# Routing weights moved ahead of the second layer for the last four experts of a small MoE block

## What was changed

The first four experts of stream 1 stay as they were, but their weights now come in one read for both images. For the last four, the weights of each image are read to all 128 partitions (CW2, two reads of two experts each). VectorE multiplies the Gelu's output with them (GW, 128x512), and the second layer works on GW and adds all four experts into bank 6. One more matmul, of 16 rows of routing weights with a block form of b2, puts the weighted b2 into that bank first. The pack of parameters grows by 128 columns for that block. GpSimd makes ten additions as before and one more; VectorE makes one pair sum and the last addition, which reads the bank. The hidden layers of steps 12 and 14 come after the second layers up to step 11.

```diff
--- before.py
+++ after.py
@@ -35,14 +35,14 @@
 BUSY = (5, 1)
 
 CW_ON_ACT = {0: 7, 1: 7, 2: 9, 3: 9}
-CHUNKS = (2, 2, 4)
-ON_POOL = 12
+BEFORE = 4
+ON_POOL = 10
 
 
 COLS_A = {"wt": 3 * QK, "bw_row": 3 * QK, "rv_row": 3 * QK, "rv_col": 3, "bw_col": 3, "bb_col": 3, "rm_col": 3,
           "gn_w_col": 1, "w_row": 3 * QK, "gn_w_row": QK, "gn_b_row": QK}
 COLS_B = {"pw": C, "bw_row": C, "rv_row": C, "rv_col": 1, "bw_col": 1, "bb_col": 1, "rm_col": 1,
-          "gate": PAIR * E, "b1": E, "gate_b": E, "b2": E}
+          "gate": PAIR * E, "b1": E, "gate_b": E, "b2": E, "b2_rows": PAIR * C}
 
 
 def spans(cols):
@@ -152,6 +152,8 @@
         cwR = sb("cwR", [PAIR * E, N])
         scratch = nc.dram_tensor("cw_rows", (PAIR, E, N), F32)
         XC = sb("XC", [P, N])
+        CW2 = sb("CW2", [P, PAIR, BEFORE, N])
+        GW = sb("GW", [P, BEFORE, TOK])
         half = sb("half", [P, STREAMS, GR, E])
         below = sb("below", [P, STREAMS, GR, E])
         above = sb("above", [P, STREAMS, GR, E])
@@ -172,8 +174,7 @@
         xc_mm sq_ok var_mm ln_ok r_ok xn_ok sumsq_ok vt_mm q_mm k_mm vt_ok mv_mm nvar_ok gln_ok rstd_ok shift_ok bias_ok
         q_ok k0_ok k1_ok s_mm nmax_ok exp_ok rden_ok rd_mm rd_ok pt_mm pt_act pt_dve pv_mm z1_ok half_ok z_ok th1_ok th2_ok y2_ok y1_ok
         prc_mm pru_mm sq20_ok xc1_ok sq21_ok var2_mm ln2_ok r2_ok tn_ok lg_mm lmax_ok lg_ok half_tanh below_ok above_ok ex_ok esum_ok rsum_ok prob_ok
-        diff0_ok diff1_ok beats_ok rank_ok cw_ok cwh_ok cwl_ok cwT_mm cwT_ok rows_out h_mm g_ok cwb_mm cw_act y_mm t_ok xr_ok sum0_ok sum1_ok pair_ok most_ok last_ok""".split()
-        names += [f"cw_spread{c}" for c in range(len(CHUNKS))]
+        diff0_ok diff1_ok beats_ok rank_ok cw_ok cwh_ok cwl_ok cwT_mm cwT_ok rows_out cw_spread cw2_spread0 cw2_spread1 gw_ok acc_mm pair10_ok h_mm g_ok cwb_mm cw_act y_mm t_ok xr_ok sum0_ok sum1_ok""".split()
         S = {n: sem(n) for n in names}
 
         block = ctx.enter_context(nc.Block())
@@ -201,7 +202,7 @@
 
             return banks[:, HB[n // 2], n % 2 * N:(n % 2 + 1) * N]
 
-        Y_AT = [2, 2, 3, 3, 6, 6, 7, 7, 2, 2, 3, 3, 6, 7, 4, 5]
+        Y_AT = [2, 2, 3, 3, 6, 6, 7, 7, 2, 2, 3, 3, 6, 6, 6, 6]
 
         def expert_out(n):
             right = n < 12 and n % 2
@@ -253,15 +254,16 @@
             sp.wait_ge(S["cwT_ok"], 2)
             sp.dma_start(scratch[:, :, :].rearrange("i e n -> (i e) n"), cwR[:, :]).then_inc(S["rows_out"], 16)
             sp.wait_ge(S["rows_out"], 16)
-            at = 0
-            for c, count in enumerate(CHUNKS):
-                for i in range(PAIR):
-                    sp.dma_start(CW[rows_of(i), 1, at:at + count, :].rearrange("p e n -> p (e n)"),
-                                 scratch[i, at:at + count, :].rearrange("e n -> (e n)").unsqueeze(0).broadcast_to(
-                                     [C, count * N])).then_inc(S[f"cw_spread{c}"], 16)
-                at += count
+            sp.dma_start(CW[:, 1, 0:E - BEFORE, :].rearrange("p e n -> p (e n)"),
+                         scratch[:, 0:E - BEFORE, :].rearrange("i e n -> i (e n)").unsqueeze(1).broadcast_to(
+                             [PAIR, C, (E - BEFORE) * N])).then_inc(S["cw_spread"], 16)
+            for h in range(2):
+                e = E - BEFORE + 2 * h
+                sp.dma_start(CW2[:, :, 2 * h:2 * h + 2, :].rearrange("p i e n -> p i (e n)"),
+                             scratch[:, e:e + 2, :].rearrange("i e n -> i (e n)").unsqueeze(0).broadcast_to(
+                                 [P, PAIR, 2 * N])).then_inc(S[f"cw2_spread{h}"], 16)
             for j in range(STREAMS):
-                sp.wait_ge(S[f"sum{j}_ok"], (E, ON_POOL - E + 1)[j])
+                sp.wait_ge(S[f"sum{j}_ok"], (E, 4)[j])
                 sp.dma_start(out[j], SUM[:, E * (j + 1) - 1, :]).then_inc(S[f"out{j}_done"], 16)
             for j in range(STREAMS):
                 sp.wait_ge(S[f"out{j}_done"], 16)
@@ -297,9 +299,9 @@
             pool.wait_ge(S["proj_ok"], 2)
             for n in range(ON_POOL):
                 add(pool, nc.gpsimd, n)
-            pool.wait_ge(S["t_ok"], ON_POOL + 2)
-            nc.gpsimd.tensor_tensor(SUM[:, ON_POOL, :], T[:, ON_POOL, :], T[:, ON_POOL + 1, :], ALU.add).then_inc(
-                S["pair_ok"], 1)
+            pool.wait_ge(S["pair10_ok"], 1)
+            pool.wait_ge(S["sum1_ok"], 2)
+            nc.gpsimd.tensor_tensor(SUM[:, 11, :], SUM[:, 10, :], SUM[:, 9, :], ALU.add).then_inc(S["sum1_ok"], 1)
 
         @block.scalar
         def _(act):
@@ -682,24 +684,27 @@
             by_expert(1)
 
             for n, (j, e) in enumerate(STEPS):
-                dve.wait_ge(S["y_mm"], n + 1 if n >= 12 else n // 2 * 2 + 2)
+                if n >= len(STEPS) - BEFORE:
+                    dve.wait_ge(S["g_ok"], n + 1)
+                    dve.wait_ge(S[f"cw2_spread{(n - 12) // 2}"], 16)
+                    nc.vector.tensor_tensor(GW[:, n - 12, :].rearrange("p (i n) -> p i n", i=PAIR),
+                                            G[:, n, :].rearrange("p (i n) -> p i n", i=PAIR), CW2[:, :, n - 12, :],
+                                            ALU.mult).then_inc(S["gw_ok"], 1)
+                    continue
+                dve.wait_ge(S["y_mm"], n // 2 * 2 + 2)
                 if j == 0:
                     weights_out(dve, n // 2)
                 else:
-                    chunk = [c for c in range(len(CHUNKS)) if sum(CHUNKS[:c + 1]) > e][0]
-                    dve.wait_ge(S[f"cw_spread{chunk}"], 16 * PAIR)
+                    dve.wait_ge(S["cw_spread"], 16)
                 nc.vector.scalar_tensor_tensor(T[:, n, :], expert_out(n), b("b2")[:, e:e + 1], CW[:, j, e, :], ALU.add,
                                                ALU.mult).then_inc(S["t_ok"], 1)
-
-            dve.wait_ge(S["sum1_ok"], ON_POOL - E)
-            dve.wait_ge(S["pair_ok"], 1)
-            nc.vector.tensor_tensor(SUM[:, n - 2, :], SUM[:, ON_POOL - 1, :], SUM[:, ON_POOL, :], ALU.add).then_inc(
-                S["most_ok"], 1)
-            dve.wait_ge(S["t_ok"], n + 1)
-            nc.vector.tensor_tensor(SUM[:, n - 1, :], T[:, n - 1, :], T[:, n, :], ALU.add).then_inc(S["last_ok"], 1)
-            dve.wait_ge(S["most_ok"], 1)
-            dve.wait_ge(S["last_ok"], 1)
-            nc.vector.tensor_tensor(SUM[:, n, :], SUM[:, n - 2, :], SUM[:, n - 1, :], ALU.add).then_inc(S["sum1_ok"], 1)
+                if n == 11:
+                    dve.wait_ge(S["t_ok"], 12)
+                    nc.vector.tensor_tensor(SUM[:, 10, :], T[:, 10, :], T[:, 11, :], ALU.add).then_inc(S["pair10_ok"], 1)
+
+            dve.wait_ge(S["sum1_ok"], 3)
+            dve.wait_ge(S["acc_mm"], 1)
+            nc.vector.tensor_tensor(SUM[:, n, :], expert_out(n), SUM[:, 11, :], ALU.add).then_inc(S["sum1_ok"], 1)
 
         @block.tensor
         def _(pe):
@@ -931,12 +936,27 @@
                 pe.wait_ge(S["g_ok"], 6 if n < 4 else n + 1)
                 if n in (4, 6):
                     weights_out(pe, n // 2)
-                if n in (8, 10, 12, 13):
-                    pe.wait_ge(S["t_ok"], {8: 2, 10: 4, 12: 6, 13: 8}[n])
+                if n in (8, 10):
+                    pe.wait_ge(S["t_ok"], n - 6)
                 for i in range(PAIR):
                     last = nc.tensor.matmul(expert_out(n)[rows_of(i), :], W2[:, e, :], G[:, n, i * N:(i + 1) * N], start=True,
                                             stop=True)
                 last.then_inc(S["y_mm"], 1)
+
+            def bias_of_weighted():
+                pe.wait_ge(S["cwT_ok"], 2)
+                pe.wait_ge(S["t_ok"], 6)
+                nc.tensor.matmul(bank[6][:, 0:N], b("b2_rows")[0:PAIR * E, :], cwR[:, :], start=True, stop=False,
+                                 skip_group_check=True)
+
+            def weighted(n):
+                j, e = STEPS[n]
+                pe.wait_ge(S["gw_ok"], n - 11)
+                for i in range(PAIR):
+                    last = nc.tensor.matmul(bank[6][rows_of(i), 0:N], W2[:, e, :], GW[:, n - 12, i * N:(i + 1) * N],
+                                            start=False, stop=(n == 15), skip_group_check=True)
+                if n == 15:
+                    last.then_inc(S["acc_mm"], 1)
 
             pe.wait_ge(S["pick_ok"], 1)
             def each(stage, *steps):
@@ -957,11 +977,10 @@
             each(second, 2, 3)
             each(weights, 2, 3)
             hidden(10)
-            each(second, 4, 5, 6, 7)
-            hidden(12)
-            each(second, 8, 9)
-            hidden(14)
-            each(second, 10, 11, 12, 13, 14, 15)
+            each(second, 4, 5, 6, 7, 8, 9, 10, 11)
+            each(hidden, 12, 14)
+            bias_of_weighted()
+            each(weighted, 12, 13, 14, 15)
 
 
 def lay_out(inputs):
@@ -997,11 +1016,15 @@
         "w_row": stacked(padded(f["qkv_w"].reshape(3, QK, QK).transpose(1, 0, 2).reshape(QK, 3 * QK))),
         "gn_w_row": rows(f["gn_w"]), "gn_b_row": rows(f["gn_b"]),
     }
+    b2_rows = np.zeros((P, PAIR * C), np.float32)
```

(3 more changed lines are left out.)

## The program it belongs to

```python
def _L0_ffn_ref(x, gate_w, gate_b, W1, b1, W2, b2):   # D, H, E = 64, 128, 8; 4*256 tokens
    logits = xf @ gate_w + gate_b
    probs = jax.nn.softmax(logits, axis=-1)
    top2_vals, top2_idx = jax.lax.top_k(probs, 2)
    cw = jnp.zeros((N, Ee)).at[jnp.arange(N)[:, None], top2_idx].add(top2_vals)

    def step(acc, params):
        w1, bb1, w2, bb2, we = params
        h = jax.nn.gelu(xf @ w1 + bb1, approximate=False)
        y = h @ w2 + bb2
        return (acc + we[:, None] * y, None)
...
t = t + _L0_ffn_ref(_ln_t(t), ...)
```

## Baseline

| | us |
|---|---|
| median of 3 runs | 51.93 (51.74 to 52.2) |
| the profiled execution | 52.16 |
| its span in the trace | 50.4 |
| PE busy | 41.9 (83% of the span) |
| VectorE (DVE) busy | 33.8 (67%) |
| ScalarE (ACT) busy | 31.3 (62%) |
| GpSimd (POOL) busy | 14.4 (29%) |

### One profiled run, no edit

How to read it: one execution, slowest core, us unless ns; L and a number is a source line. 1 busy time by engine, 2 the same in 40 slices (tenths; PEclk the granted TensorE clock), 3 DMA queues, 4 the chain that set the end, 5 groups by cost and what they waited for, 6 DMA issues and landing times.

```text
span 50.4 us, 911 instructions
## 1 busy us (share of the span) xinstructions
PE 41.9 (83%) x282; PEld 29.2 (58%) x282; DVE 33.8 (67%) x119; ACT 31.3 (62%) x73; POOL 14.4 (29%) x26
## 2 busy tenths in 40 slices
PE   3999958989694999999999998999999999990000
PEld 1997536876393678576687683574566556640000
DVE  2709825789998996755559989985923906349820
ACT  0904499894979593599596599999388083800000
POOL 4699000000003500000000000000588788878100
PEclk9999999999999999999999999999999999999999
DMA  0497830000000000000000000000003649800002
GB/s 0 80 279 203 301 153 8 0 0 0 0 0 0 6 0 0 0 13 6 0 0 0 0 0 0 0 0 0 13 0 141 197 115 262 204 30 0 0 11 93
DMA packets 1668, 2.67 MB, mean 53 GB/s; under 512 B 240, under 2 KB 1024, under 8 KB 1664
## 3 DMA queue, kind: packets, MB, share of 16 engines
q1 hardware_dynamic: 1520, 2.50, 17.2%
q10 hardware_dynamic: 144, 0.12, 0.7%
HBM read 2.34 MB, written 0.28 MB: 52 GB/s over the span
## 4 chain that ended last, share of the span: by engine, by line
PE 36%; DVE 25%; POOL 17%; issue 6%; ACT 6%; POOLq 2%; DVEq 0%
POOL SUM L235 17%; PE banks L709 5%; PE banks L799 4%; DVE nmax L539 4%; PE banks L717 4%; PE banks L729 3%; ACT PX L360 3%; PE banks L781 2%; PE banks L816 2%; DVE Q L497 2%; PE banks L892 2%; PE banks L807 2%; PE banks L937 2%; PE banks L824 2%; DVE XR L607 2%
## 5 line engine op out<-in xcount | busy, mean ns | idle before, releaser
L407 ACT ACTIVATE G<-banks,PB 128x512 f32<-128x512 f32 x16 | 9.8, 694 | 2.7 <-PE banks L892 2.7
L691 DVE SCALAR_TENSOR_TENSOR T<-banks,PB,CW 128x256 f32<-128x256 f32 x16 | 6.8, 474 | 4.8 <-PE banks L937 2.8
L892 PE MATMUL banks<-TN,W 64*128 64x256 f32 x64 | 8.5, 396 | 0.0
L937 PE MATMUL banks<-G,W 128*64 128x256 f32 x64 | 8.0, 387 | 0.0
L235 POOL TENSOR_TENSOR SUM<-T,SUM 128x256 f32<-128x256 f32 x10 | 7.3, 729 | 1.4
L892 PEld LDWEIGHTS banks<-TN,W 64*128 64x128 f32 x64 | 5.7, 186 | 1.9 <-issue 0.7
L235 POOL TENSOR_TENSOR SUM<-T,XR 128x256 f32<-128x256 f32 x2 | 1.5, 727 | 18.6 <-DVE T L691 18.6
L937 PEld LDWEIGHTS banks<-G,W 128*64 128x64 f32 x64 | 4.1, 136 | 2.9 <-issue 1.2
L360 ACT ACTIVATE PX<-banks,nmax 128x256 f32<-128x256 f32 x8 | 3.7, 472 | 1.0 <-DVE nmax L539 1.0
L293 POOL TENSOR_TENSOR pw_bd<-pw,own 128x256 f32<-128x256 f32 x1 | 0.6, 613 | 11.0 <-DVE pwc L528 11.0
L709 PE MATMUL banks<-const-float32-0.0 128*128 128x128 f32 x14 | 3.3, 390 | 0.0
(11 more groups left out here) (138 smaller groups left out, 79.3 us busy)
## 6 DMA issues: line engine op xcount, KB each, us to landing
W<-in_w SPq DMA_DIRECT2D x1, 512.0 KB, 5.3
CW<-cw_rows SPq DMA_DIRECT2D x4, 128.0 KB, 3.4
CW<-cw_rows SPq DMA_DIRECT2D x2, 256.0 KB, 4.6
X<-in_x SPq DMA_DIRECT2D x2, 128.0 KB, 2.7
W<-in_w SPq DMA_DIRECT2D x1, 256.0 KB, 5.5
out_y<-SUM SPq DMA_DIRECT2D x2, 128.0 KB, 2.1
PA<-in_pack_a ACTq DMA_DIRECT2D x1, 118.5 KB, 2.8
PB<-in_pack_b SPq DMA_DIRECT2D x1, 118.0 KB, 3.4
```

Source lines behind the costliest of these rows:

```text
L407: nc.scalar.activation(G[:, n, :].rearrange("p (i t) -> p i t", i=PAIR), hidden_out(n), ACT.Gelu, bias=b("b1")[:, e:e + 1]).then_inc(S["g_ ...
L691: nc.vector.scalar_tensor_tensor(T[:, n, :], expert_out(n), b("b2")[:, e:e + 1], CW[:, j, e, :], ALU.add, ALU.mult).then_inc(S["t_ok"], 1)
L892: last = nc.tensor.matmul(hidden_out(m)[:, i, :], W1[rows_of(i), STEPS[m][1], :], TN[rows_of(i), j, :], start=True, stop=True)
L937: last = nc.tensor.matmul(expert_out(n)[rows_of(i), :], W2[:, e, :], G[:, n, i * N:(i + 1) * N], start=True, stop=True)
```

## On the chip

The kernel now needs 18.2% more time.

The changed kernel takes 61.53 us (60.93 to 63.95, 4 runs) against 52.06 us before (51.74 to 52.22, 4 runs): a ratio of 1.182, with an interval of 1.173 to 1.191. The forecast was 51.2 us.

A forecast was written before the change was run, and what follows sets the result against it. Behind nearly pauseless TensorE, VectorE and the routing-weight reads were taken to decide the end. Gelu output at 43.3, products to 46.1, matmuls to 46.8 and last addition to 47.4, 0.8 us before 48.24, gave 51.2 us, range 50.6 to 52.1.

The forecast's parts named there:

- alone, from 36.73: First read of the routing weights, 512 KB: estimated at about 4.2 us, landing at 40.9, in time if by 41.1.
- a landing 5.3 us after issue: First read lands at 42.0, every product shifts by a microsecond, giving 52.2 us; slower by over 1% had chance 0.12.
- pieces of 2 KB flow slowly: Second and third read, in 2 KB pieces, flow slowly: alternative to the late first read; slower by over 1%: 0.12.
- the forecast of 0.8 us faster: End of the kernel: the last addition ends at 47.4 instead of 48.24; faster by over 1% had chance 0.58.
- the forecast's sum: Tail: second layers to 41.4, hidden 12 to 42.5, Gelu 43.3, products 46.1, matmuls 46.8, last addition 47.4.
- the sum has 8.5: Before the first product: Gelu output at 43.3, with T 8 to 11 and one addition (1.7 plus 0.43) made by then.
- had allowed 2.8 us for the four: Four VectorE products of 128x512 at about 0.68 each, after the Gelu output at 43.3, ending at 46.1.
- the forecast had allowed full speed: Last matmuls on TensorE: the last pair takes 0.5 us (1.95 over 4), with semaphores ending at 46.8.
- what decided the old end: Last 15 us: behind TensorE, VectorE and the routing-weight reads decide; last read releases four T operations at 45.16.
- the four products would cost 0.68 each: VectorE products of 128x512: each should cost about what the reduction of that width costs, 0.68 us.
- GpSimd's sum: GpSimd's work in the tail: ends earlier, near 45.1 us, and no longer counts.

## Looking back

### Why the prediction was wrong

**The main cause is the access pattern of one read, which the forecast costed by its bytes alone.** The change reads the weights of the first four experts of the second stream, for both images, in one transfer whose source is written as 2 x 64 rows. In the changed kernel it took 13.96 us from issue to landing; once the bulk of the other transfers was through, 0.13 of the sixteen DMA engines were busy (two of them), at 52 GB/s. VectorE waited 10.44 us for it. Made as two reads of 64 rows each, with the same bytes and all else kept, the kernel took 53.45 us instead of 61.53. Put alone into the kernel before, the pattern raised its time from 51.83 to 60.13 us (one execution). With 4 x 32 rows in the changed kernel the read took 11.24 us, the busy share after the other transfers had ended was 0.27, four engines, and the kernel took 60.33 us (one execution). In these runs the slowest dimension of the transfer decides how many engines work on it.

**The failed step.** The forecast said that the first read, "alone, from 36.73", takes about 4.2 us, from a 512 KB load at the start that took 5.3. That load has 128 rows as its slowest dimension; the source of this one has 2. The bytes were the same, but this read ran on two engines, and it took 13.96 us in place of 4.2. No rival in the forecast had the mechanism: the worst that it considered was a landing 5.3 us after issue. Its other worry was that pieces of 2 KB flow slowly. That was not borne out: with the first read split, the DMA engines moved 291 GB/s between 41 and 44 us, when these pieces were on their way.

**The order of the rest was right, and its sizes were short.** Had only the first read been split, the forecast of 0.8 us faster would still have missed: that kernel was 3.7% slower than the one before. In its profile, taken at full clock, 14.1 us pass from the transposed weights (cwR) to the end of the last addition, where the kernel before has 13.4 and the forecast's sum 12.6 (34.84 to 47.4). In the profile of the same kernel with half the bytes in its later reads they were 14.8. Three terms make the difference:

- The first reads: 1.4 us, the largest. Split, they let VectorE start 5.60 us after issue and not 4.2, and the first product starts 9.9 us after cwR where the sum has 8.5. It is not the doubled later reads: with half of their bytes left out it was still 5.29 us. In the kernel before, VectorE needed just 256 KB of them for its first two operations of that stream and started at 41.71 us, 4.98 after the first issue.
- VectorE and GpSimd hold each other up. A product of 128x512 takes 0.68 us, as forecast, but the second took 1.21 with an addition on GpSimd beside it (1.11 us there, 0.73 otherwise), and VectorE's pair sum took 0.74 instead of 0.42. With the addition on GpSimd moved away, all four products took 0.68 and 2.48 us together instead of 3.02. Little of this is beyond the sum, which had allowed 2.8 us for the four: 0.2 us. The Trainium skill, "SBUF — State Buffer", on SBUF's two separate sides, states that a VectorE operation with two inputs in SBUF and a GpSimd operation that reads SBUF exclude each other for a whole instruction; the 0.42 and 0.68 us operations that became 0.74 and 1.21 agree.
- TensorE's clock: up to 1.0 us. The last matmuls now wait for VectorE, where before they ran without a pause, and TensorE stands for 1.4 to 1.7 us between its last matmul of earlier work and the products. In the profiles of two of three kernels with the split read its granted clock fell to half (1.2 of 2.4 GHz) in the tail. In one of them the last twelve matmuls took 2.83 us, against 1.86 at full clock, and from the first product to the end of the last addition it took 5.24 us instead of 4.26, with the same 3.02 us of products; the forecast had allowed full speed. The wait does not explain the fall by itself: the kernel that kept the full clock in its profile had waited 1.73 us, and what decides it stays open. In the changed kernel itself TensorE stood for 10.17 us, and its sixteen took 3.96 us.

Two lines of work from the timeline of the kernel before, VectorE's start and GpSimd's additions:

```profile
36.65 5.96 POOL L235 TENSOR_TENSOR SUM<-T,SUM 128x256 f32<-128x256 f32 x7
...
41.71 0.88 DVE L691 SCALAR_TENSOR_TENSOR T<-banks,PB,CW 128x256 f32<-128x256 f32 x2 [1.36 <-DMA CW<-cw_rows]
...
43.44 2.48 POOL L235 TENSOR_TENSOR SUM<-T,SUM 128x256 f32<-128x256 f32 x3
```

The forecast named VectorE and the reads as what decided the old end. The trace has GpSimd beside them: from 35.78 to 46.84 us it made thirteen additions of 0.73 us with hardly a pause, and the chain of waits runs through them. The forecast was right that the four products would cost 0.68 each by themselves, and that GpSimd's sum, now eleven additions, would leave the path that sets the end: with the first read split it ends at 46.27 us, and the last product at 48.02.

### What to carry to other kernels

Before two transfers are merged into one, look at the slowest dimension of both sides: one read of 2 x 64 rows landed after 13.96 us, and as two reads of 64 rows the same bytes landed within 5.60, though that is one issue more. In a profile, a busy DMA share that stays at a small flat value (0.13 is 2 of 16) beside a long wait was here the sign that the work sat on few engines; the bytes are then to be divided by the rate of those few. When multiplying is moved ahead of a matmul, count also what now stands behind it in series: VectorE's products, their meeting with GpSimd, and a TensorE that may run its last matmuls at half clock.

### What the runs showed of the hardware that was not expected

- Two engines alone moved 52 GB/s and four 87. Windows with nearly all sixteen busy had from 206 GB/s (with the read of 4 x 32 rows among them) to 291 (with the first read split). So an engine moved 22 to 26 GB/s where few worked and 13 to 18 in those windows; what sets the second is not shown. Halving a transfer's bytes per engine cut its landing only from 13.96 to 11.24 us while other transfers ran beside it.
- Transfers issued behind a slow one on the same queue landed behind it, also those that are spread over more engines: the second and third read of the changed kernel took 14.6 and 15.5 us, and the store of the first stream 11.0 us, against 2.5 with the first read split.
- Two-input operations with both inputs in SBUF on VectorE and additions on GpSimd stretch each other (0.68 to 1.21 us on VectorE, 0.73 to 1.11 on GpSimd), while VectorE's operations that read PSUM took 0.47 us beside GpSimd as without it.
